# Small steps moved from GpSimd and ScalarE to VectorE in the third stage, with a new written order for all engines

## The chip, the cores and the metric

One core of a Trainium2 chip runs the whole program in one launch. The metric is the device time of one execution, in microseconds (us). The engines of the core that matter here are TensorE (PE in the profile, its weight loads PEld), VectorE (DVE), ScalarE (ACT), GpSimd (POOL) and SyncE (SP), which issues most of the transfers. Each runs its own instructions in the order in which they are written, and waits on semaphores that the others raise.

## The reference

A batch of 64 sequences x of 128 tokens by 128 features, with a context of 77 keys for each, goes through four layers. Each layer is a cross attention and then a feed-forward part, each added to x behind a layer norm. The change lies in one stage, which for each of the 64 elements computes this, all in float32 unless said:

```
z  = x_mid + moe0(x_mid)                      # the expert rows are fetched by index
x1: z += softmax(q k^T) v                     # 1 head, q from norm(z), k and v from the context
f1: h  = quant(norm(z))                       # round to 127 steps of the row's largest value
    h  = conv1d(h @ w1, 3 taps) + b           # 512 features
    u  = quant(silu(h)); z += u @ w2          # w1, w2 rounded to -1, 0, 1
x2: p  = softmax(sim(norm(z), context))       # 77 keys
    hq = p @ context; hc = softmax over the tokens of the row maxima, times norm(z)
    z += [n, hq, n*hq, n*hc] @ W_qv + b       # n = norm(z)
f2: xnT_all[:, e] = norm(z)^T                 # for the next stage
```

## The kernel before

The program is four parts, one behind the other. Part 1b has a loop over expert blocks and then the stage of the change, which the text calls the third stage: L1403 is its first VectorE instruction of an element, L1211 its last ScalarE one. It begins at 1463 us of the span and ends at 2042 us.

**Four chains.** Each element e passes through the chains x1, f1, x2 and f2 in turn. A chain is written as one Python generator for each engine, which yields at the end of every step. Steps have names, such as `f1.uq`, and one engine's step raises that engine's semaphore by one.

**The written order.** What an engine does next is fixed by a text, one for each engine: `ACT_C`, `DVE_C`, `PE_C` and `POOL_C`. `Order` reads `name@n` as "in turn p do this step for element p - n". So a turn holds each step once, for elements up to five or more apart, and in the steady part each turn finishes one element. The engines don't meet at the end of a turn; they only wait for each other's steps. A wait blocks everything that is written behind it on that engine.

**Steps of a norm.** VectorE computes the statistics (`stats`, L1390) and their mean and variance (`aggr`, L1393). GpSimd adds 1e-5 (`eps`, L1112) and raises to -0.5 (`rstd`, L1115). VectorE then subtracts and scales (`norm`, L1396). There are four norms in an element.

**Steps of f1.** VectorE finds the row's largest value and rounds (`amax`, `inv`, `scale`, `round`, `xq`, L1424 to L1436). TensorE transposes (`f1.T`, L1286), ScalarE copies out (`f1.xT`, L1170). TensorE then applies the three taps of the convolution, each a float32 product 512 columns wide, in the steps `f1.tap0`, `f1.tap1` (L1292) and `f1.z` (L1294), which also adds the bias row (L1295). The three steps stand apart in `PE_C`, with other steps between. ScalarE takes the tanh (L1175), VectorE makes silu, its largest value and the scale (`silu` L1440, `uamax` L1443, `uclip` L1446, `urec` L1449, `uscale` L1452 and L1453). ScalarE multiplies and adds the rounding constant (`f1.uround`, L1178), VectorE takes it off again (`f1.uq`, L1458). TensorE transposes the four quarters (`f1.uqT`, L1301), ScalarE copies (L1181), TensorE multiplies (`f1.down`, L1306), and VectorE adds to z (`f1.x`, L1461).

**Steps of x2.** Behind the norm, TensorE transposes (`x2.T`, L1315), ScalarE makes two copies (`x2.xT`, L1187 and L1188), TensorE computes the scores (`x2.S`, L1318 and L1319). VectorE takes the row's largest (`x2.max`, L1470) and the score of a row (`x2.score`, L1473). ScalarE takes the exponential (`x2.exp`, L1191), VectorE the reciprocal (`x2.rden`, L1476), ScalarE scales the probabilities (`x2.P`, L1194). TensorE transposes them and the scores (`x2.PT`, L1322 and L1323), ScalarE copies, VectorE takes the largest over the tokens (`x2.M`, L1479), TensorE spreads it to all rows (`x2.Mb`, L1326), VectorE negates (`x2.negM`, L1482), ScalarE takes the exponential (`x2.p`, L1200). TensorE computes hq and the sums (`x2.hq`, L1332 to L1334), ScalarE copies it (`x2.kT`, L1203), VectorE divides and multiplies (`rsum`, `hc`, `ehq`), ScalarE scales (`x2.feat`, L1206), TensorE makes the output (`x2.out`, L1339 and L1340), VectorE adds it (`x2.x`, L1493).

**Steps of x1.** TensorE: `x1.T` L1259, `x1.qkv` L1262 to L1265, `x1.S` L1270, `x1.PT` L1273, `x1.y` L1276; ScalarE copies or takes the exponential behind each.

SyncE loads z and the context of element e + 6 once `f2.xT` of element e is done (L1091), and GpSimd fetches the expert rows (L1123).

Of the kernel before, what the change touches and what calls it, by code (L numbers as in the profile page):

```python
# [25 lines left out]
ALU = mybir.AluOpType  # L26
ACT = mybir.ActivationFunctionType
# [6 lines left out]
BATCH, TOK, DIM = 64, 128, 128  # L34
# [17 lines left out]
LN_EPS = 1e-5  # L52
ROUND = float(1.5 * 2 ** 23)
# [74 lines left out]
def take_turns(steps, chains):  # L128
# [37 lines left out]
ACT_C = """  # L166
    x1.PT@1 x2.exp@4 x2.P@4 f1.uqT@3 x2.PT@4 x1.xT f2.xT@5 f1.tanh@2 x2.p@4 x1.qkv f1.xT@1 x2.kT@4 x2.xT@3 x1.exp
    x2.feat@4 f1.uround@2
"""
DVE_C = """  # L170
    f1.scale@2 x2.negM@5 f1.round@2 f1.xq@2 x2.norm@4 f1.silu@3 f1.uamax@3 f1.uclip@3 x1.max@1 x2.rsum@5 f1.urec@3
    x2.hc@5 f1.uscale@3 x2.ehq@5 x1.rden@1 x1.z x2.max@4 x1.stats x2.score@4 f1.uq@3 x1.aggr x2.x@5 x2.rden@4
    f2.stats@5 f2.aggr@5 x1.x@1 x1.norm f1.stats@1 f1.aggr@1 f2.norm@5 f1.x@3 x2.M@4 x2.stats@3 f1.norm@1 x2.aggr@3
    f1.amax@1 f1.inv@1
"""
PE_C = """
    x1.y@1 f1.uqT@3 f1.tap1@2 x2.PT@4 f1.down@3 x1.T f1.z@2 f2.T@5 x2.Mb@4 x1.qkv f1.T@1 x2.hq@4 x2.T@3 x1.S f1.tap0@1
    x2.S@3 x1.PT x2.out@4
"""
POOL_C = """  # L180
    f1.eps@5 f1.rstd@5 x2.eps@7 x2.rstd@7 in.gather x1.eps@3 x1.rstd@3 f2.eps@8 f2.rstd@8
"""
# [765 lines left out]
def part_1b(nc, d, shared):  # L948
# [6 lines left out]
    NB, NC = 6, 6  # L955
    LAST = BATCH - 1
    with ExitStack() as ctx:
        def sb(name, shape, dt=F32):
            return ctx.enter_context(nc.sbuf_tensor(name, shape, dt))
# [34 lines left out]
        minus_half = sb("minus_half1", [128, 1])  # L994
        round_col = sb("round_col1", [128, 1])
        ROWS = 65
# [29 lines left out]
        p_z = p_gv[1]  # L1026
# [69 lines left out]
        @block.gpsimd  # L1096
        def _(pool):
            nc.gpsimd.memset(minus_half[:], -0.5).then_inc(consts_done, 1)
            nc.gpsimd.memset(round_col[:], ROUND).then_inc(consts_done, 1)
            nc.gpsimd.memset(ones_bf[:], 1.0).then_inc(consts_done, 1)  # L1100
            nc.gpsimd.memset(row_bv[:], 0.0).then_inc(consts_done, 1)
            nc.gpsimd.memset(row_bq[:], 0.0).then_inc(consts_done, 1)
            nc.gpsimd.memset(row_bc[:], 0.0).then_inc(consts_done, 1)
            for s in range(NC):
                nc.gpsimd.memset(xqT[s][:], 0.0).then_inc(consts_done, 1)
            pool.wait_ge(consts_done, 6 + NC)

            def rstd(p):
                def chain(e):
                    s = e % NC  # L1110
                    pool.wait_ge(dve_done, DVE_M.value(f"{p}.aggr", e))
                    nc.gpsimd.tensor_scalar(col[s][:, 8:9], col[s][:, 7:8], LN_EPS, None, ALU.add).then_inc(pool_done, POOL_M.did(f"{p}.eps", e))  # L1112
                    yield
                    pool.wait_ge(pool_done, POOL_M.value(f"{p}.eps", e))
                    nc.gpsimd.tensor_tensor(col[s][:, 9:10], col[s][:, 8:9], minus_half[:], ALU.pow).then_inc(pool_done, POOL_M.did(f"{p}.rstd", e))  # L1115
                    yield
                return chain

            def gather(e):
                s = e % NC  # L1120
                if e >= NC:
                    pool.wait_ge(dve_done, DVE_M.value("x1.z", e - NC))
                nc.gpsimd.indirect_dma_start(ya[s][:], None, rows[:, :], bass.IndirectOffsetOnAxis(ap=slots[:, e:e + 1], axis=0)).then_inc(gathered[s], 16)  # L1123
                nc.gpsimd.memset(col[s][:, 47:48], 0.0).then_inc(pool_done, POOL_M.did("in.gather", e))
                yield

            for s in range(NB):
                pool.wait_ge(block_out[s], 16 * len(range(s, BLOCKS, NB)))
            go_through(POOL_M, {"in": gather, "x1": rstd("x1"), "f1": rstd("f1"), "x2": rstd("x2"), "f2": rstd("f2")})

        @block.scalar
        def _(act):
# [34 lines left out]
            def f1(e):  # L1167
                s, r = e % NC, e % 3
                act.wait_ge(pe_done, PE_M.value("f1.T", e))
                nc.scalar.copy(xqT[s][:, 1:1 + TOK], p_t[:, 128:256]).then_inc(act_done, ACT_M.did("f1.xT", e))  # L1170
                yield
                act.wait_ge(pe_done, PE_M.value("f1.z", e))
                if e >= 3:
                    act.wait_ge(dve_done, DVE_M.value("f1.uq", e - 3))
                nc.scalar.activation(u[r][:], p_z[:, e % 2, :], ACT.Tanh, scale=0.5).then_inc(act_done, ACT_M.did("f1.tanh", e))  # L1175
                yield
                act.wait_ge(dve_done, DVE_M.value("f1.uscale", e))
                nc.scalar.activation(u[r][:], u[r][:], ACT.Identity, scale=col[s][:, 19:20], bias=round_col[:]).then_inc(act_done, ACT_M.did("f1.uround", e))  # L1178
                yield
                act.wait_ge(pe_done, PE_M.value("f1.uqT", e))  # L1180
                nc.scalar.copy(uqT[r][:], p_u[:, 0:256].bitcast(BF16)).then_inc(act_done, ACT_M.did("f1.uqT", e))  # L1181
                yield

            def x2(e):
# [6 lines left out]
                nc.scalar.activation(prob[s][:], p_s[:, 128:128 + KEYS], ACT.Exp, bias=col[s][:, 16:17], accum_out=col[s][:, 17:18]).then_inc(act_done, ACT_M.did("x2.exp", e))  # L1191
                yield
                act.wait_ge(dve_done, DVE_M.value("x2.rden", e))
                nc.scalar.activation(prob[s][:], prob[s][:], ACT.Copy, scale=col[s][:, 18:19]).then_inc(act_done, ACT_M.did("x2.P", e))  # L1194
                yield
# [20 lines left out]
            act.wait_ge(weights_in, 16 * len(weight_loads))  # L1216
            act.wait_ge(consts_done, 6 + NC)
            act.wait_ge(setup_pe, 2)
# [4 lines left out]
        def _(pe):  # L1223
# [55 lines left out]
            def f1(e):  # L1279
# [9 lines left out]
                if e >= 2:  # L1289
                    pe.wait_ge(dve_done, DVE_M.value("f1.silu", e - 2))  # L1290
                for tap in range(2):
                    nc.tensor.matmul(p_z[:, e % 2, :], xqT[s][:, tap:tap + TOK], w_conv[:, tap, :], start=(tap == 0), stop=False).then_inc(pe_done, PE_M.did(f"f1.tap{tap}", e))  # L1292
                    yield
                nc.tensor.matmul(p_z[:, e % 2, :], xqT[s][:, 2:2 + TOK], w_conv[:, 2, :], start=False, stop=False)  # L1294
                nc.tensor.matmul(p_z[:, e % 2, :], ones_bf[:], row_bc[:], start=False, stop=True).then_inc(pe_done, PE_M.did("f1.z", e))  # L1295
# [14 lines left out]
            def x2(e):  # L1310
# [9 lines left out]
                yield  # L1320
                pe.wait_ge(act_done, ACT_M.value("x2.P", e))
                nc.tensor.transpose(p_s[0:KEYS, 256:384], prob[s][:], ident[:])  # L1322
# [33 lines left out]
            pe.wait_ge(weights_in, 16 * len(weight_loads))  # L1356
            pe.wait_ge(consts_done, 6 + NC)
            pe.wait_ge(setup_dve, 2)
# [14 lines left out]
        def _(dve):  # L1373
# [11 lines left out]
            def after(name, e):  # L1385
                dve.wait_ge(dve_done, DVE_M.value(name, e))

            def norm(p, e, dst):
                s = e % NC
                nc.vector.bn_stats(col[s][:, 0:6], z[s][:]).then_inc(dve_done, DVE_M.did(f"{p}.stats", e))  # L1390
                yield
                after(f"{p}.stats", e)
                nc.vector.bn_aggr(col[s][:, 6:8], col[s][:, 0:6]).then_inc(dve_done, DVE_M.did(f"{p}.aggr", e))  # L1393
                yield
                dve.wait_ge(pool_done, POOL_M.value(f"{p}.rstd", e))
                nc.vector.tensor_scalar(xn[s][:], z[s][:], col[s][:, 6:7], col[s][:, 9:10], ALU.subtract, ALU.mult).then_inc(dve_done, DVE_M.did(f"{p}.norm", e))  # L1396
                yield
# [20 lines left out]
            def f1(e):  # L1418
# [35 lines left out]
                yield  # L1454
                dve.wait_ge(act_done, ACT_M.value("f1.uround", e))
                if e >= 3:
# [7 lines left out]
            def x2(e):  # L1464
# [7 lines left out]
                after("x2.max", e)  # L1472
                nc.vector.tensor_scalar(c[:, 19:20], p_s[:, 206:207], c[:, 16:17], b_sim[:], ALU.subtract, ALU.add).then_inc(dve_done, DVE_M.did("x2.score", e))  # L1473
                yield
                dve.wait_ge(act_done, ACT_M.value("x2.exp", e))
                nc.vector.reciprocal(c[:, 18:19], c[:, 17:18]).then_inc(dve_done, DVE_M.did("x2.rden", e))  # L1476
                yield
                dve.wait_ge(act_done, ACT_M.value("x2.PT", e))
# [60 lines left out]
            dve.wait_ge(weights_in, 16 * len(weight_loads))  # L1539
            dve.wait_ge(consts_done, 6 + NC)  # L1540
            flat = w_dn1[:].rearrange("p k n -> p (k n)")
# [757 lines left out]
```

## Time and profile before

| what | value |
|---|---|
| median of 3 runs | 3565.73 us (3564.32 to 3566.94) |
| the profiled execution's own time | 3564.32 us |
| its span, first to last instruction | 3562.5 us |
| mean granted TensorE clock over the span | 0.889 |
| third stage, first L1403 to last L1211 | 1463.4 to 2042 us |
| steady part, 1500 to 2000 us: share of time busy | PE 98%, DVE 95%, ACT 71%, POOL 51% |

A row of the profile page or of the trace gives a start and a duration in us, the engine, the line of the kernel, and the tiles. Matmuls are pipelined: their recorded ends are modelled, and the next one usually starts before the recorded end. An idle time in brackets names what ended it.

### The profile page before, as it was taken

The page shows a single profiled execution, that of the slowest core. Times are in us where ns is not written, and L with a number is a line of the kernel's source. Part 1 is how long each engine was busy: PE and PEld are TensorE (multiplying, and loading weights), DVE is VectorE, ACT ScalarE, POOL GpSimd, SP SyncE. Part 2 cuts the span into 40 slices and gives each one's busy share as a digit, 9 for nine tenths or more (in the row PEclk, how much of TensorE's full clock was granted, in tenths as well). Part 3 has the DMA queues.
Part 4 walks back from the last instruction along what each step waited for, and adds up shares of the span by engine and source line. Part 5 has one row for each costly group of instructions (what it writes and reads, how often), then busy time and mean ns, then how long its engine had stood idle before and what let it go on. Part 6 is the DMA issues. An engine that isn't in the chain of part 4 may idle for free. (4 is left out here: it accounts for less than half of the span.)

```text
span 3562.5 us, 79771 instructions
## 1 busy us (share of the span) xinstructions
PE 3039.9 (85%) x28490; PEld 2167.2 (61%) x28490; DVE 2634.5 (74%) x7259; ACT 2375.1 (67%) x6529; POOL 839.1 (24%) x1436
## 2 busy tenths in 40 slices
PE   6999999999998599699999767554588888888887
PEld 5666666666666366467776533234476676767666
DVE  2777777777776244699999667883788888888885
ACT  2888998998997255377777502310688788887885
POOL 0232232233232000255555200000112122121221
PEclk9999999999998599799999878777788888888887
DMA  1011111111110111011111000002000000000000
GB/s 42 17 35 30 30 34 31 30 31 34 30 30 24 61 43 43 27 34 34 34 34 35 18 10 0 0 21 85 3 13 12 13 12 13 13 11 14 11 14 8
DMA packets 173530, 90.20 MB, mean 25 GB/s; under 512 B 43971, under 2 KB 169541, under 8 KB 173156
## 3 DMA queue, kind: packets, MB, share of 16 engines
q1 hardware_dynamic: 160612, 72.67, 7.4%
q0 software_dynamic: 4096, 8.40, 0.7%
q8 instruction: 229, 3.75, 0.5%
q10 hardware_dynamic: 8448, 4.20, 0.4%
q14 instruction: 145, 1.19, 0.1%
HBM read 42.86 MB, written 42.34 MB: 24 GB/s over the span
## 5 line engine op out<-in xcount | busy, mean ns | idle before, releaser
L2152 DVE TENSOR_TENSOR th<-tf 128x2048 f32<-128x2048 f32 x256 | 585.1, 2288 | 46.2 <-PE p_rho L2054 38.1
L1999 ACT ACTIVATE th<-th 128x2048 f32<-128x2048 f32 x256 | 488.9, 1911 | 0.2 <-DVE th L2152 0.2
L2054 PE MATMUL p_rho<-th,w_row 128*32 128x128 f32 x8192 | 321.8, 306 | 56.8 <-ACT th L1999 56.8
L2054 PEld LDWEIGHTS p_rho<-th,w_row 128*32 128x32 f32 x8192 | 240.7, 122 | 95.9 <-ACT th L1999 63.5
L594 ACT ACTIVATE probf<-fs,colf 128x128 f32<-128x128 f32 x1024 | 278.7, 385 | 4.7 <-DVE colf L890 1.4
L565 ACT ACTIVATE prob<-prob,col 128x77 f32<-128x77 f32 x1024 | 269.8, 355 | 6.7 <-DVE col L845 6.6
L2010 ACT ACTIVATE tl<-tf 128x128 f32<-128x128 f32 x832 | 255.9, 395 | 0.0
L1665 PE MATMUL acc<-xnT_all,wT 128*128 x384 | 196.7, 675 | 62.6 <-ACT stage L1705 34.0
L2115 PE MATMUL p_f<-w_exp,xm 128*128 128x128 f32 x1024 | 238.7, 427 | 0.0
L2115 PEld LDWEIGHTS p_f<-w_exp,xm 128*128 128x128 f32 x1024 | 222.1, 329 | 6.6
L1950 POOL TENSOR_SCALAR colf<-colf 128x1 f32<-128x1 f32 x64 | 16.4, 256 | 790.0 <-DVE colf L2134 790.0
L1665 PEld LDWEIGHTS acc<-xnT_all,wT 128*128 128x128 f32 x384 | 82.0, 218 | 175.0 <-issue 168.8
L890 DVE TENSOR_REDUCE colf<-fs 128x8 f32<-128x1024 f32 x128 | 156.8, 1225 | 27.2 <-PE fs L732 24.6
L841 DVE TENSOR_TENSOR prob<-xs,bias 128x616 f32<-128x616 f32 x128 | 101.6, 794 | 77.8 <-PE fp L743 61.2
L599 ACT COPY probTf<-fp 128x1024 f32<-128x1024 f32 x128 | 132.8, 1037 | 29.5 <-PE fp L743 29.5
L1115 POOL TENSOR_TENSOR col<-col,minus_half 128x1 f32<-128x1 f32 x256 | 146.5, 572 | 21.3
L729 PE MATMUL fs<-kblkf,qTf 32*128 32x512 f32 x512 | 148.1, 655 | 0.0
L492 POOL TENSOR_TENSOR colc<-colc,minus_half 128x1 f32<-128x1 f32 x64 | 35.0, 546 | 467.9 <-DVE colc L912 461.2
L743 PE MATMUL fp<-ident,probf 128*128 128x128 f32 x1024 | 140.8, 283 | 3.1 <-ACT xncT L544 1.8
L688 PE MATMUL xp<-ident,prob 128*77 128x128 f32 x1024 | 142.2, 283 | 0.3 <-DVE x L831 0.3
L1379 DVE SCALAR_TENSOR_TENSOR hb<-tb,p_gv 128x512 f32<-128x512 f32 x67 | 46.1, 688 | 126.3 <-ACT tb L1139 126.3
L1292 PE MATMUL p_gv<-w_conv,xqT 128*128 128x512 f32 x256 | 139.4, 626 | 0.0
(421 smaller groups left out, 8154.7 us busy)
## 6 DMA issues: line engine op xcount, KB each, us to landing
rows<-zeros SPq DMA_DIRECT2D x64, 256.0 KB, 2.5
cxT<-in_ctxT SPq DMA_DIRECT2D x128, 38.5 KB, 2.0
xb<-rows SPq DMA_DIRECT2D x67, 64.0 KB, 1.8
rows<-yb SPq DMA_DIRECT2D x67, 64.0 KB, 1.6
x<-in_x SPq DMA_DIRECT2D x64, 64.0 KB, 1.8
x_mid<-x SPq DMA_DIRECT2D x64, 64.0 KB
z<-x_mid SPq DMA_DIRECT2D x64, 64.0 KB
x_next<-z SPq DMA_DIRECT2D x64, 64.0 KB, 1.5
```

What stands on the lines that cost most here:

```text
L565: last = nc.scalar.activation(scores, scores, ACT.Exp, bias=col0[s][:, 16 + HALF * hf + h:17 + HALF * hf + h])
L594: last = nc.scalar.activation(probf[s][:, hf, h * TOK:(h + 1) * TOK], fs[:, h // GROUP, (h % GROUP) * TOK:(h % GROUP + 1) * TOK], ACT.Exp, ...
L688: last = nc.tensor.transpose(xp[0:KEYS, h // GROUP, (h % GROUP) * TOK:(h % GROUP + 1) * TOK], prob0[s][:, hf, h * KEYS:(h + 1) * KEYS], id ...
L729: nc.tensor.matmul(fs[:, b, :], qTf[s][g0:g0 + GROUP * HDIM, :], kblkf[s][g0:g0 + GROUP * HDIM, :, :], start=True, stop=False, tile_positi ...
L890: nc.vector.tensor_reduce(colf[s][:, 16 + HALF * hf:16 + HALF * (hf + 1)], fs[:].rearrange("p b (h k) -> p (b h) k", h=GROUP), X_AXIS, ALU ...
L1115: nc.gpsimd.tensor_tensor(col[s][:, 9:10], col[s][:, 8:9], minus_half[:], ALU.pow).then_inc(pool_done, POOL_M.did(f"{p}.rstd", e))
L1665: last = nc.tensor.matmul(acc[n][:, k, :], wT[:, m, k * CH:(k + 1) * CH], xnT_all[:, bass.ds((r * 2 + n) * TTILE, TTILE)], start=True, sto ...
L1999: nc.scalar.activation(b[:], b[:], ACT.Tanh).then_inc(act_done, ACT_L.did(f"t{c}.tanh", e))
L2010: last = nc.scalar.activation(tl[r][:, k, :], tf[s][:, FEAT:FEAT + TOK], ACT.Tanh, bias=tf[s][:, CHUNKS * KT + k:CHUNKS * KT + k + 1])
L2054: last = nc.tensor.matmul(p_rho[r][ROWS * b:ROWS * (b + 1), 0:TOK], w_row[:, ROWS - 1 - a:2 * ROWS - 1 - a], tanh[:, k, :], start=(a == 0) ...
L2115: last = nc.tensor.matmul(p_f[:, 256:256 + DIM], xm[r][:, n, :], w_exp[:, n, :], start=False, stop=(n == MOE3 - 1))
L2152: nc.vector.tensor_tensor(th[i % NT][:], tf[s][:, n * KT:(n + 1) * KT].unsqueeze(2).to_broadcast([128, KT, TOK]), tf[s][:, FEAT:FEAT + TOK ...
```

## The change

It moves three kinds of step and writes all four orders of this stage anew.

- `eps` of the four norms goes from GpSimd to VectorE, as a step of its own behind `aggr`.
- `f1.uround` goes from ScalarE to VectorE, right ahead of `f1.uq`.
- `x2.P` goes from ScalarE to VectorE.
- `x2.score` becomes two VectorE steps, `x2.smax` and `x2.score`.
- The taps of the convolution become one step of TensorE: `f1.tap0` and `f1.tap1` are gone, and `f1.z` issues all three taps and the bias.
- `ACT_C`, `DVE_C`, `PE_C` and `POOL_C` are new.
- The constant tile `round_col` is not needed, with its memset and one count in `consts_done`.

```diff
 """
 F2_BEHIND = 3
 ACT_C = """
-    x1.PT@1 x2.exp@4 x2.P@4 f1.uqT@3 x2.PT@4 x1.xT f2.xT@5 f1.tanh@2 x2.p@4 x1.qkv f1.xT@1 x2.kT@4 x2.xT@3 x1.exp
-    x2.feat@4 f1.uround@2
+    x2.feat@5 f1.xT@2 x1.PT@1 f1.uqT@3 x2.exp@4 x2.PT@4 x1.xT f1.tanh@2 x2.p@4 x1.qkv x2.kT@4 f2.xT@5 x2.xT@3 x1.exp
 """
 DVE_C = """
-    f1.scale@2 x2.negM@5 f1.round@2 f1.xq@2 x2.norm@4 f1.silu@3 f1.uamax@3 f1.uclip@3 x1.max@1 x2.rsum@5 f1.urec@3
-    x2.hc@5 f1.uscale@3 x2.ehq@5 x1.rden@1 x1.z x2.max@4 x1.stats x2.score@4 f1.uq@3 x1.aggr x2.x@5 x2.rden@4
-    f2.stats@5 f2.aggr@5 x1.x@1 x1.norm f1.stats@1 f1.aggr@1 f2.norm@5 f1.x@3 x2.M@4 x2.stats@3 f1.norm@1 x2.aggr@3
-    f1.amax@1 f1.inv@1
+    f1.amax@2 x2.P@5 f2.norm@6 f1.inv@2 x1.norm@1 f1.x@4 x2.M@5 x2.stats@4 x2.aggr@4 f1.scale@2 x2.eps@4 x2.negM@5
+    f1.round@2 f1.silu@3 x2.norm@4 f1.uamax@3 x2.rsum@5 x1.max@1 x2.hc@5 f1.xq@2 f1.uclip@3 x2.ehq@5 f1.urec@3
+    x1.rden@1 f1.uscale@3 x2.max@4 f1.uround@3 f1.uq@3 x2.smax@4 x2.x@5 x1.x@1 f1.stats@1 x2.score@4 f1.aggr@1
+    f2.stats@5 f1.eps@1 x1.z f2.aggr@5 x1.stats f2.eps@5 x2.rden@4 x1.aggr f1.norm@1 x1.eps
 """
 PE_C = """
-    x1.y@1 f1.uqT@3 f1.tap1@2 x2.PT@4 f1.down@3 x1.T f1.z@2 f2.T@5 x2.Mb@4 x1.qkv f1.T@1 x2.hq@4 x2.T@3 x1.S f1.tap0@1
-    x2.S@3 x1.PT x2.out@4
+    x2.S@4 x1.PT@1 f1.T@2 x2.out@5 x1.y@1 f1.uqT@3 f1.z@2 x2.PT@4 f1.down@3 x1.T x2.Mb@4 x1.qkv f2.T@5 x2.hq@4 x2.T@3
+    x1.S
 """
 POOL_C = """
-    f1.eps@5 f1.rstd@5 x2.eps@7 x2.rstd@7 in.gather x1.eps@3 x1.rstd@3 f2.eps@8 f2.rstd@8
+    f1.rstd@2 f2.rstd@6 x1.rstd@1 x2.rstd@4 in.gather
 """
 ACT_D = """
     x3.exp@3 f3.kT@5 t3.tanh@2 x3.PT@3 t2.tanh@2 ta.tanh@1 f3.xT@4 t0.tanh@1 x3.xT x3.rho@2 f3.exp@4 x3.gate@3
...
-                    pool.wait_ge(dve_done, DVE_M.value(f"{p}.aggr", e))
-                    nc.gpsimd.tensor_scalar(col[s][:, 8:9], col[s][:, 7:8], LN_EPS, None, ALU.add).then_inc(pool_done, POOL_M.did(f"{p}.eps", e))
-                    yield
-                    pool.wait_ge(pool_done, POOL_M.value(f"{p}.eps", e))
+                    pool.wait_ge(dve_done, DVE_M.value(f"{p}.eps", e))
                     nc.gpsimd.tensor_tensor(col[s][:, 9:10], col[s][:, 8:9], minus_half[:], ALU.pow).then_inc(pool_done, POOL_M.did(f"{p}.rstd", e))
...
-                act.wait_ge(dve_done, DVE_M.value("f1.uscale", e))
-                nc.scalar.activation(u[r][:], u[r][:], ACT.Identity, scale=col[s][:, 19:20], bias=round_col[:]).then_inc(act_done, ACT_M.did("f1.uround", e))
...
-                act.wait_ge(dve_done, DVE_M.value("x2.rden", e))
-                nc.scalar.activation(prob[s][:], prob[s][:], ACT.Copy, scale=col[s][:, 18:19]).then_inc(act_done, ACT_M.did("x2.P", e))
...
-                for tap in range(2):
-                    nc.tensor.matmul(p_z[:, e % 2, :], xqT[s][:, tap:tap + TOK], w_conv[:, tap, :], start=(tap == 0), stop=False).then_inc(pe_done, PE_M.did(f"f1.tap{tap}", e))
-                    yield
-                nc.tensor.matmul(p_z[:, e % 2, :], xqT[s][:, 2:2 + TOK], w_conv[:, 2, :], start=False, stop=False)
+                for tap in range(3):
+                    nc.tensor.matmul(p_z[:, e % 2, :], xqT[s][:, tap:tap + TOK], w_conv[:, tap, :], start=(tap == 0), stop=False)
                 nc.tensor.matmul(p_z[:, e % 2, :], ones_bf[:], row_bc[:], start=False, stop=True).then_inc(pe_done, PE_M.did("f1.z", e))
...
-                pe.wait_ge(act_done, ACT_M.value("x2.P", e))
+                pe.wait_ge(dve_done, DVE_M.value("x2.P", e))
...
+                after(f"{p}.aggr", e)
+                nc.vector.tensor_scalar(col[s][:, 8:9], col[s][:, 7:8], LN_EPS, None, ALU.add).then_inc(dve_done, DVE_M.did(f"{p}.eps", e))
...
-                dve.wait_ge(act_done, ACT_M.value("f1.uround", e))
+                after("f1.uscale", e)
+                nc.vector.tensor_scalar(u[r][:], u[r][:], c[:, 19:20], ROUND, ALU.mult, ALU.add).then_inc(dve_done, DVE_M.did("f1.uround", e))
+                yield
+                after("f1.uround", e)
...
-                nc.vector.tensor_scalar(c[:, 19:20], p_s[:, 206:207], c[:, 16:17], b_sim[:], ALU.subtract, ALU.add).then_inc(dve_done, DVE_M.did("x2.score", e))
+                nc.vector.scalar_tensor_tensor(c[:, 18:19], c[:, 16:17], -1.0, p_s[:, 206:207], ALU.mult, ALU.add).then_inc(dve_done, DVE_M.did("x2.smax", e))
+                yield
+                after("x2.smax", e)
+                nc.vector.tensor_scalar(c[:, 19:20], c[:, 18:19], b_sim[:], None, ALU.add).then_inc(dve_done, DVE_M.did("x2.score", e))
                 yield
                 dve.wait_ge(act_done, ACT_M.value("x2.exp", e))
                 nc.vector.reciprocal(c[:, 18:19], c[:, 17:18]).then_inc(dve_done, DVE_M.did("x2.rden", e))
+                yield
+                after("x2.rden", e)
+                nc.vector.tensor_scalar(prob[s][:], prob[s][:], c[:, 18:19], None, ALU.mult).then_inc(dve_done, DVE_M.did("x2.P", e))
```

## Rows read from the trace of the kernel before

**Rows 1.** Timeline of VectorE: start us, us, engine, line, operation, tiles, count

```profile
1701.43 0.34 DVE L1461 SCALAR_TENSOR_TENSOR z<-p_ht,col,z 128x128 f32<-128x128 f32 x1
1701.69 0.27 DVE L1479 TENSOR_REDUCE col<-p_ht 1x1 f32<-1x128 f32 x1
...
1703.96 0.68 DVE L1440 SCALAR_TENSOR_TENSOR u<-u,p_gv 128x512 f32<-128x512 f32 x1
1704.67 0.69 DVE L1443 TENSOR_REDUCE col<-u 128x1 f32<-128x512 f32 x1
...
1709.87 0.34 DVE L1461 SCALAR_TENSOR_TENSOR z<-p_ht,col,z 128x128 f32<-128x128 f32 x1
```

**Rows 2.** Busy time by stretch: us, PE, PEld, DVE, ACT, POOL, PEclk, DMA, GB/s

```profile
1500.00:2000.00 500.00, 487.82 (x3200) 351.15 (x3200) 476.98 (x2250) 354.32 (x1245) 255.07 (x586) 1.00 0.13 33
```

**Rows 3.** Line L1549, same shape as the new f1.uround: ns min/median/max

```profile
L1549 DVE TENSOR_SCALAR w_up<-w_up,prep x1: 486/486/486, 1444.2 to 1444.2; 128x512 f32<-128x512 f32 x1
```

**Rows 4.** Groups by line, VectorE, 1500 to 2000 us: busy us, mean ns

```profile
L1433 DVE TENSOR_SCALAR xn<-xn,col 128x128 f32<-128x128 f32 x60 | 17.2, 287 | 0.0
...
L1446 DVE TENSOR_SCALAR col<-col 128x1 f32<-128x1 f32 x59 | 9.0, 153 | 2.1
```

**Rows 5.** The same, GpSimd

```profile
L1115 POOL TENSOR_TENSOR col<-col,minus_half 128x1 f32<-128x1 f32 x237 | 135.6, 572 | 19.7
```

**Rows 6.** Timeline of TensorE, columns as in rows 1

```profile
1700.55 0.27 PE L1322 MATMUL p_ht<-ident,prob 128*77 128x128 f32 x1
...
1700.76 0.39 PE L1306 MATMUL p_ht<-w_dn_q,uqT 128*128 128x128 bf16 x4
...
1701.11 1.02 PE L1294 MATMUL p_gv<-w_conv,xqT 128*128 128x512 f32 x2
...
1702.18 0.27 PE L1348 MATMUL p_io<-ident,xn 128*128 128x128 f32 x1
1702.39 0.38 PE L1326 MATMUL p_ht<-col,ones 1*128 1x1 f32 x2
...
1703.42 0.22 PE L1265 MATMUL p_gv<-row_bv,ones_bf 65*77 65x128 bf16 x1
...
1704.01 0.29 PE L1332 MATMUL p_io<-col,xn 128*128 128x1 f32 x2
...
1704.38 0.47 PE L1334 MATMUL p_io<-probT,cx 77*128 77x128 f32 x2
...
1704.98 1.07 PE L1292 MATMUL p_gv<-w_conv,xqT 128*128 128x512 f32 x2
1705.88 0.34 PE L1318 MATMUL p_ht<-cxT,qT 128*128 128x77 f32 x2
...
1706.55 0.46 PE L1339 MATMUL p_io<-w_qv,xnT 128*128 128x128 f32 x2
...
1707.85 0.39 PE L1301 MATMUL p_ht<-ident_bf,uq 128*128 128x128 bf16 x4
```

**Rows 7.** Timeline of ScalarE between x2.kT and x2.xT

```profile
1704.88 0.27 ACT L1203 COPY kT<-p_io 128x128 f32<-128x128 f32 x1 [0.31 <-PE p_io L1334]
1705.05 0.47 ACT L1187 ACTIVATE qT<-p_ht,sim_col 128x128 f32<-128x128 f32 x1
1705.40 0.27 ACT L1188 COPY xnT<-p_ht 128x128 f32<-128x128 f32 x1
```

**Rows 8.** Timeline of TensorE's weight loads

```profile
1705.72 0.35 PEld L1318 LDWEIGHTS p_ht<-cxT,qT 128*128 128x128 f32 x2 [0.51 <-ACT xnT L1188]
```

**Rows 9.** Busy time by stretch in the drain, columns as in rows 2

```profile
2008.00:2010.00 2.00, 2.00 (x13) 1.27 (x13) 1.93 (x9) 1.24 (x5) 0.00 (x0) 0.98 0.03 8
2010.00:2014.00 4.00, 4.00 (x19) 3.29 (x19) 1.85 (x8) 2.17 (x6) 0.49 (x2) 0.59 0.06 16
```

**Rows 10.** Timeline of TensorE in the drain

```profile
2016.80 0.38 PE L1332 MATMUL p_io<-col,xn 128*128 128x1 f32 x2 [0.73 <-ACT col L1200]
...
2018.61 0.45 PE L1318 MATMUL p_ht<-cxT,qT 128*128 128x77 f32 x2 [0.76 <-ACT xnT L1188]
```

More of the change, by code:

```diff
@@ L994, in part_1b @@
         minus_half = sb("minus_half1", [128, 1])
-        round_col = sb("round_col1", [128, 1])
         ROWS = 65
@@ L1098, in _ @@
             nc.gpsimd.memset(minus_half[:], -0.5).then_inc(consts_done, 1)
-            nc.gpsimd.memset(round_col[:], ROUND).then_inc(consts_done, 1)
             nc.gpsimd.memset(ones_bf[:], 1.0).then_inc(consts_done, 1)
@@ L1105, in _ @@
                 nc.gpsimd.memset(xqT[s][:], 0.0).then_inc(consts_done, 1)
-            pool.wait_ge(consts_done, 6 + NC)
+            pool.wait_ge(consts_done, 5 + NC)
             def rstd(p):
@@ L1191, in x2 @@
                 nc.scalar.activation(prob[s][:], p_s[:, 128:128 + KEYS], ACT.Exp, bias=col[s][:, 16:17], accum_out=col[s][:, 17:18]).then_inc(act_done, ACT_M.did("x2.exp", e))
-                yield
-                act.wait_ge(dve_done, DVE_M.value("x2.rden", e))
-                nc.scalar.activation(prob[s][:], prob[s][:], ACT.Copy, scale=col[s][:, 18:19]).then_inc(act_done, ACT_M.did("x2.P", e))
                 yield
@@ L1216, in _ @@
             act.wait_ge(weights_in, 16 * len(weight_loads))
-            act.wait_ge(consts_done, 6 + NC)
             act.wait_ge(setup_pe, 2)
@@ L1290, in f1 @@
                     pe.wait_ge(dve_done, DVE_M.value("f1.silu", e - 2))
-                for tap in range(2):
-                    nc.tensor.matmul(p_z[:, e % 2, :], xqT[s][:, tap:tap + TOK], w_conv[:, tap, :], start=(tap == 0), stop=False).then_inc(pe_done, PE_M.did(f"f1.tap{tap}", e))
-                    yield
-                nc.tensor.matmul(p_z[:, e % 2, :], xqT[s][:, 2:2 + TOK], w_conv[:, 2, :], start=False, stop=False)
+                for tap in range(3):
+                    nc.tensor.matmul(p_z[:, e % 2, :], xqT[s][:, tap:tap + TOK], w_conv[:, tap, :], start=(tap == 0), stop=False)
                 nc.tensor.matmul(p_z[:, e % 2, :], ones_bf[:], row_bc[:], start=False, stop=True).then_inc(pe_done, PE_M.did("f1.z", e))
@@ L1356, in _ @@
             pe.wait_ge(weights_in, 16 * len(weight_loads))
-            pe.wait_ge(consts_done, 6 + NC)
+            pe.wait_ge(consts_done, 5 + NC)
             pe.wait_ge(setup_dve, 2)
@@ L1476, in x2 @@
                 nc.vector.reciprocal(c[:, 18:19], c[:, 17:18]).then_inc(dve_done, DVE_M.did("x2.rden", e))
+                yield
+                after("x2.rden", e)
+                nc.vector.tensor_scalar(prob[s][:], prob[s][:], c[:, 18:19], None, ALU.mult).then_inc(dve_done, DVE_M.did("x2.P", e))
                 yield
@@ L1539, in _ @@
             dve.wait_ge(weights_in, 16 * len(weight_loads))
-            dve.wait_ge(consts_done, 6 + NC)
+            dve.wait_ge(consts_done, 5 + NC)
             flat = w_dn1[:].rearrange("p k n -> p (k n)")
```

## The prediction

> **What bounds the kernel now.** I read the busy time by stretch first, then the groups by line for the third stage, then the timelines of the engines over one turn, and last the drain of the stage. In the steady part VectorE is busy 477 us of 500 and TensorE 488 by its modelled ends, at a granted clock of 1.00; ScalarE and GpSimd have room [rows 2]. `f1.x` starts at 1701.43 and again at 1709.87, so a turn takes 8.44 us, and 2250 instructions in 500 us are 38 in a turn. All 38 rows of VectorE between those two [rows 1] show one pattern: an instruction that needs nothing starts 0.08 us before the recorded end of the one ahead (`x2.M`: 1701.69 against 1701.77), and one that needs its direct predecessor starts 0.03 after it (`uamax` behind `silu`: 1704.67 against 1704.64). The starts that come later than the first kind sum to 1.4 us. So VectorE has 7.0 us of work in a turn and 1.4 of pauses, nearly all behind its own steps. TensorE has the same kind of overlap, 0.16 to 0.17 (1704.98 + 1.07 against 1705.88), and its pauses in the turn are short [rows 6]. VectorE sets the pace, with TensorE close behind.
>
> **VectorE's part.** It gets seven instructions, 45 instead of 38. Each is its recorded time less the 0.08.
> - Four `eps`: the nearest row is a tensor_scalar on one column, 0.153 [rows 4], so 4 x 0.07 = 0.29.
> - `f1.uround`: the same operation on the same shape stands in the set-up at 0.486 [rows 3], so 0.41.
> - `x2.P`, 77 columns with a pointer scalar: between the 0.153 of one column and the 0.287 of 128 [rows 4], so 0.07 to 0.21; I take 0.20, near the 128.
> - `x2.score` split in two: one instruction more on one column, 0.07 to 0.2; I take 0.1.
> That is 1.0 us, and the work becomes 8.0. The new order puts other steps between most pairs that need each other. Three still stand directly behind what they need (`x2.aggr`, `f1.uq`, `f1.stats`), at 0.11 each, and a few short ones add 0.1. VectorE alone would turn in 8.4 us: the added work is paid with the old pauses, and nothing is gained or lost.
>
> **What is taken away.** ScalarE loses `uround` and `x2.P`, GpSimd loses `eps`. Both had room, so this is worth nothing in itself. A norm still goes to GpSimd and back: 0.15 for `eps`, about 0.1 to be seen, 0.57 for the power [rows 5], and 0.04 back, 0.85 in all. In the new order the `norm` steps come 0.8 us or more behind `eps`; the rest costs at most 0.05 each, and lies inside the slack found below. The loads still follow `f2.xT` by SyncE and come most of a turn ahead of `x1.z`: nothing. The memset and the count are in the set-up, behind other work: nothing.
>
> **TensorE's part.** Here the new order is written against the transfers between engines. All three taps stand in one block between `f1.uqT` and `x2.PT`, and `f1.down` stands behind both. I follow one turn from the start of `f1.uqT` to its next start, all at full clock.
> - `f1.uqT` to the first tap: 0.39 less 0.17, 0.22. Taps and bias: 0.90 twice, and 1.07 from the third to `f2.T`, 2.87 [rows 6]. Sum 3.09.
> - `x2.PT` 0.21, `f1.down` to its recorded end 0.39 [rows 6], 0.03 until VectorE sees it (as from 1704.85 to 1704.88 in rows 6 and 7). `f1.x` can start at 3.72.
> - `x2.M` is written behind `f1.x`: 0.26, then 0.27 for itself [rows 1], then 0.05 until TensorE takes it (1705.67 to 1705.72) [rows 7, 8]. `x2.Mb` starts at 4.30. Until there TensorE has only `x1.T` to do and stands for 0.65.
> - Behind `x2.Mb` are queued `x1.qkv`, `f2.T` and `x2.hq`: 1.03 and 0.06 to the end of `x1.qkv`, 0.11 for `f2.T`, 0.84 to the recorded end of `x2.hq` (1704.01 to 1704.85) [rows 6]. That is 6.34, and ScalarE has it at 6.37.
> - ScalarE: `x2.kT` 0.17 until the next, the now interposed `f2.xT` as much, `x2.xT` 0.62 (1705.05 to 1705.67), 0.05 back [rows 7, 8]. `x2.S` starts at 7.38. TensorE had done `x2.T` and `x1.S` by 6.47 and stands for 0.91. Before, the second half of the tap work lay over just this wait: `f1.tap0` runs from 1704.98 to 1705.88 [rows 6].
> - `x2.S` to `x2.out` 0.67, `x2.out` and `x1.y` to `f1.uqT` 1.30 [rows 6]. Sum 9.35.
> VectorE's way from `x2.S` to `f1.uqT` is no longer: at most 0.67, 0.27, 0.49, 0.03, 0.49 and 0.05, 2.00 against 1.97, where I take `x2.max` at `x2.M`'s time and `uq` at `uround`'s as upper bounds. So the loop of TensorE closes in 9.35 us, 0.91 more than now, and VectorE waits inside it. The first five turns fill the pipe and wait on single chains anyway; I leave them and the drain as they are (together within 5 us). That gives 58 turns x 0.91 = +53 us, against the profiled execution's 3564.3 us: 3617. That execution is 1.4 us under the median, which I let pass.
>
> **The clock.** A turn now has two stands of TensorE, 0.65 and 0.91 (0.5 and 0.75 by recorded ends), and only short products between them. The steady part never had that, and its clock is 1.00 [rows 2]. The drain has it: between pauses of 0.73 and 0.76 only short products run [rows 10]. There the granted clock drops to its lower level of 1.2 GHz twice. The first drop comes at the end of 2008 to 2010 and holds, by the means 0.98 and 0.59, for 0.1 + 3.3 = 3.4 us [rows 9]. A product then takes twice its time, so a drop costs up to 1.7 us, and it would fall on `x2.out` and the taps, on the path. I take 1.5. Between no turn and every turn I take every second one: +0.75, a turn of 10.1, and 58 x 1.66 = +96 us: 3660.
>
> The Trainium skill, "TensorE: Matmul & The Clock Gate", section "HAM oscillation — how this bites in real kernels", makes long idle gaps of TensorE the thing to avoid; by that rule stands under 1 us would cost no clock, and the sum would stay at 3617. The same page's section "A second HAM failure mode: psum-queue depth-cycling" says that frequent short idle times between groups of matmuls are enough to make the clock swing; by it the sum is 3660. The drain speaks for the second.
>
> **Rivals.**
> - *The clock holds.* The loop is as above and the clock stays at 1.00: 3617, with 3600 to 3630 for an error of 0.3 us in the loop. For it: every step comes from a row. Against it: the drain.
> - *The clock drops in every turn.* 9.35 + 1.7, 58 x 2.61 = +151: 3715.
> - *VectorE keeps the pace.* If TensorE's stands are shorter than I find, because `f1.down` or `x2.hq` end earlier against VectorE, the turn is VectorE's 8.4 plus cross waits of 0.1 to 0.5: 3568 to 3600. For it: VectorE is full and gets more work.
> - *No slower.* The new order hides all waits and VectorE's fixed pauses are its only ones. With `x2.P` and `smax` at their lower bounds the turn is 8.2 to 8.45: 3550 to 3567. It decides this way if TensorE's loop closes under 8.4, that is if both stands together are under 0.6 us instead of 1.56. Against it: the wait behind `f1.x` and `x2.M` can't shrink, since each is a handover that a row shows.
>
> **How the numbers follow.** The chances: clock drops in part of the turns 0.50 (3630 to 3690), clock holds 0.25, every turn 0.06, VectorE's pace 0.12, no slower 0.07. The time is that of the first, 3660. The range of 3600 to 3690 takes in the first two, 0.75, and the upper edge of the fourth; the first one alone has 3630 to 3690. A measurement can tell about 0.2% (7 us) from no change. Slower by more than that has 0.93, the same 0.03, faster 0.04.
>
> **What would show it.** In the steady part the turn, from `f1.x` to `f1.x`, should be 9.35 at full clock. TensorE should stand ahead of `x2.Mb` for a step of VectorE and ahead of `x2.S` for `x2.xT` of ScalarE, by about 0.5 and 0.75 us recorded. VectorE's busy time should fall below 90% though it does more, with a wait ahead of `f1.x`. `uround` should be 0.49. The clock should be 0.8 to 0.9 in the mean, with drops of 3.4 us. It is wrong if VectorE is still busy 95% or more (then its own work paces), or if the clock is 1.00 (then 3617).

## The result

| kernel | median us | lowest to highest | ratio to before, 95% interval |
|---|---|---|---|
| before, same chip and session | 3565.99 | 3564.32 to 3566.94 | 1 |
| changed | 3682.66 | 3680.53 to 3686.89 | 1.033 (1.0311 to 1.0347) |

The change costs 117 us. The forecast was 3660 with a range to 3690: right in direction, in mechanism and in the length of a turn at full clock, and 23 us short in the sum.

The busy time by stretch of the changed kernel, with the columns of [rows 2]:

```profile
1500.00:1600.00 100.00, 90.10 (x518) 64.64 (x519) 86.48 (x441) 48.68 (x184) 32.82 (x58) 0.91 0.09 25
...
1500.00:2100.00 600.00, 544.61 (x3148) 398.57 (x3149) 517.09 (x2628) 292.86 (x1112) 198.19 (x350) 0.90 0.11 28
```

VectorE does more and is busy for less: 517.1 of 600 us, 86%, where it was 95% [rows 2]. TensorE falls from 98% to 91%, and its granted clock from 1.00 to 0.90. Nothing is full any more: the engines wait for each other in a loop.

`f1.x` is now L1452. Its starts in the VectorE timeline of the changed kernel:

```profile
1744.04 0.35 DVE L1452 SCALAR_TENSOR_TENSOR z<-p_ht,col,z 128x128 f32<-128x128 f32 x1
...
1753.39 0.35 DVE L1452 SCALAR_TENSOR_TENSOR z<-p_ht,col,z 128x128 f32<-128x128 f32 x1
...
1762.73 0.35 DVE L1452 SCALAR_TENSOR_TENSOR z<-p_ht,col,z 128x128 f32<-128x128 f32 x1
...
1775.39 0.35 DVE L1452 SCALAR_TENSOR_TENSOR z<-p_ht,col,z 128x128 f32<-128x128 f32 x1 [1.65 <-PE p_ht L1291]
```

Two turns of 9.35 and 9.34 us, then one of 12.66, in which VectorE waits 1.65 us for `f1.down` (L1291). Of the 63 turns 36 are of the first kind (9.34 or 9.35), 11 take 10.97 or 10.98 and 11 take 12.4 to 12.7; five others, most of them at the ends of the stage, fit none of these. Before, 58 of the 63 took 8.43 to 8.47.

TensorE's timeline from 1740 to 1753, the rows that answer to [rows 6] and [rows 8]:

```profile
1740.32 0.39 PE L1286 MATMUL p_ht<-ident_bf,uq 128*128 128x128 bf16 x4
...
1743.97 0.33 PE L1246 MATMUL p_gv<-ident,xn 128*128 128x128 f32 x1
1744.64 0.38 PE L1311 MATMUL p_ht<-col,ones 1*128 1x1 f32 x2 [0.34 <-DVE col L1476]
...
1746.71 0.45 PE L1257 MATMUL p_gv<-kT,qT 128*128 128x77 f32 x2
1747.71 0.45 PE L1303 MATMUL p_ht<-cxT,qT 128*128 128x77 f32 x2 [0.56 <-ACT xnT L1179]
...
1749.67 0.39 PE L1286 MATMUL p_ht<-ident_bf,uq 128*128 128x128 bf16 x4
1749.90 2.79 PE L1279 MATMUL p_gv<-w_conv,xqT 128*128 128x512 f32 x6
...
1752.97 0.38 PE L1291 MATMUL p_ht<-w_dn_q,uqT 128*128 128x128 bf16 x4
```

Both stands are where the forecast put them: ahead of `x2.Mb` (L1311) for `x2.M` on VectorE (L1476), and ahead of `x2.S` (L1303) for `x2.xT` on ScalarE (L1179). The `f1.uqT` of the turn before starts at 1740.32. Counted from it, `f1.x` starts at 3.72 (1744.04), `x2.Mb` at 4.32 (1744.64), `x2.S` at 7.39 (1747.71), and the next `f1.uqT` at 9.35. The forecast had 3.72, 4.30, 7.38 and 9.35.

The clock in the long turn, again by stretch:

```profile
1766.00:1768.00 2.00, 1.60 (x8) 1.60 (x9) 1.63 (x11) 0.96 (x6) 0.00 (x0) 0.61 0.41 105
1768.00:1770.00 2.00, 2.00 (x11) 1.93 (x11) 0.76 (x4) 0.42 (x2) 0.00 (x0) 0.50 0.00 0
1770.00:1772.00 2.00, 2.00 (x8) 1.24 (x8) 1.65 (x11) 0.90 (x3) 0.36 (x1) 0.50 0.11 33
1772.00:1774.00 2.00, 2.00 (x4) 0.76 (x3) 1.74 (x11) 0.00 (x0) 1.35 (x3) 0.68 0.00 0
```

The clock is at its lower level for 1.56 + 2 + 2 + 1.28 = 6.8 us, twice the length of the drop that the drain of before had shown [rows 9]. It falls just behind the stand ahead of `x2.S`, and TensorE runs the output products and half the taps at half speed.

Where the time went, by `f1.x` in the traces: from the first to the last it took 532.4 us before and 644.3 after, +112. Of this the loop at full clock is 63 x 0.91 = 57, and the other 55, by difference, are the clock. The first `f1.x` comes 8 us later (1498.1 against 1490.3). The way from the last `f1.x` to the end of the stage is the same.

### The profile page after: what moved, and what is told of

Read it like the earlier page. It is cut to its first block and busy times, and to the rows that moved or that the text cites. A ratio compares the mean times of both kernels' runs of the same rounds, so it can differ in the third digit from the quotient of the medians.

```text
span 3683.3 us, 79834 instructions
## 1 busy us (share of the span) xinstructions
PE 3112.4 (85%) x28490; PEld 2223.3 (60%) x28490; DVE 2687.1 (73%) x7707; ACT 2309.9 (63%) x6401; POOL 778.5 (21%) x1179
## 5 line engine op out<-in xcount | busy, mean ns | idle before, releaser
L1279 PE MATMUL p_gv<-w_conv,xqT 128*128 128x512 f32 x384 | 199.6, 661 | 0.0
L568 ACT COPY probT<-xp 77x1024 f32<-77x1024 f32 x128 | 131.0, 1023 | 7.3 <-PE xp L687 7.3
```

## The experiments

Each kernel ran beside the kernel before on the same chip. A turn is from `f1.x` to `f1.x` in the VectorE timeline, and "at full clock" is the length that most of the turns without a drop of the clock have. The orders are shown in part.

| kernel | median us | ratio to before, 95% | turn at full clock | mean turn |
|---|---|---|---|---|
| changed | 3682.7 | 1.033 (1.0311 to 1.0347) | 9.35 | 10.23 |
| changed, stands filled | 3633.6 | 1.0193 (1.0178 to 1.0209) | 9.43 | 9.45 |
| changed, `f2.xT` earlier | 3689.4 | 1.035 (1.0334 to 1.0366) | 9.23 | 10.24 |
| changed, taps apart | 3681.4 | 1.0327 (1.0309 to 1.0344) | 10.02 | 10.24 |
| before, one block of taps | 3690.4 | 1.0346 (1.0328 to 1.0365) | 9.72 | 10.39 |
| before, `eps` on VectorE | 3588.3 | 1.0051 (1.0033 to 1.0069) | 8.83 | 8.84 |
| before, `uround` on VectorE | 3586.7 | 1.0057 (1.0039 to 1.0075) | 8.80 | 8.80 |
| all moves, new order | 3625.4 | 1.0164 (1.0149 to 1.018) | 8.76 | 9.69 |
| all moves, new order, filled | 3587.2 | 1.0055 (1.0037 to 1.0073) | 8.76 | 8.80 |
| no moves, new order | 3550.7 | 0.9961 (0.9947 to 0.9975) | 8.20 | 8.20 |

The mean turn is that of the ninth to the 55th of the 63 turns. It is read from one execution of each kernel; that of "all moves, new order" took 3634.4 us, 9 more than the median.

**Is it the clock? Filling the stands.**

```
# x1.T, behind its waits
+ nc.tensor.matmul(p_a[:, 0:192], ident[:], w_conv[:, 0, 0:192], start=True, stop=True)
# x1.S, behind the product
+ if e >= 3:
+     pe.wait_ge(dve_done, DVE_M.value("f1.x", e - 3))
+     for n in range(2):
+         nc.tensor.matmul(p_u[:, 0:192], ident[:], w_conv[:, 0, 0:192], start=True, stop=True)
```

> The changed kernel with idle products in TensorE's two stands: one of 192 columns ahead of x1.T, two of 192 columns behind x1.S, into parts of PSUM that nobody reads. Results are unchanged. My theory (the loop of handovers is 9.35 us and the rest of the lengthening, 0.88 us in the mean turn, is the clock): the clock stays at 1.00, nearly every turn is 9.35 to 9.5 us, and the time is 3683 - 62 x 0.8 = 3633 us, 3625 to 3640. Rival, the long turns come from VectorE or from the loop itself: more work on TensorE makes it no faster, 3683 us or more.

Measured 3633.6. TensorE gets more work and the kernel is 49 us faster. Its busy time by stretch and two starts of `f1.x`:

```profile
1700.00:1800.00 100.00, 99.80 (x634) 72.95 (x633) 94.67 (x478) 51.68 (x201) 37.34 (x66) 1.00 0.11 30
```

```profile
1702.68 0.35 DVE L1457 SCALAR_TENSOR_TENSOR z<-p_ht,col,z 128x128 f32<-128x128 f32 x1
1712.11 0.35 DVE L1457 SCALAR_TENSOR_TENSOR z<-p_ht,col,z 128x128 f32<-128x128 f32 x1
```

The clock is 1.00 and the turns are 9.43. I put the 0.08 over 9.35 down to the filling itself, 5 us in all. So the clock's share of the loss is shown by taking it away: 3682.7 - 3633.6 = 49 us, or 54 without the cost of the filling, beside the 55 found above. The other 66 to 68 us are the loop, those 5 us of filling, and a first `f1.x` that comes 5 us late. The rival falls.

**Is `x2.xT` on the loop? `f2.xT` earlier.**

```
 ACT_C:
-  x1.qkv x2.kT@4 f2.xT@5 x2.xT@3
+  x1.qkv f2.xT@5 x2.kT@4 x2.xT@3
```

> The changed kernel with f2.xT ahead of x2.kT on ScalarE, not between x2.kT and x2.xT. My theory (x2.hq, x2.kT, f2.xT, x2.xT, x2.S is on the loop that closes the turn): turns at full clock take 9.35 - 0.17 = 9.18 us. The mean turn follows only if the share of turns with a drop stays as it is: 3672 us; if drops become more frequent it stays at 3683. Rival, VectorE's own work paces: turns at full clock stay at 9.35 us.

```profile
1702.36 0.35 DVE L1452 SCALAR_TENSOR_TENSOR z<-p_ht,col,z 128x128 f32<-128x128 f32 x1
1711.59 0.35 DVE L1452 SCALAR_TENSOR_TENSOR z<-p_ht,col,z 128x128 f32<-128x128 f32 x1
...
1723.91 0.35 DVE L1452 SCALAR_TENSOR_TENSOR z<-p_ht,col,z 128x128 f32<-128x128 f32 x1 [1.48 <-PE p_ht L1291]
```

The turn at full clock is 9.23, 0.12 shorter: the step is on the loop, and VectorE's own work does not pace, though 0.05 less came than was counted. The median is no better, 3689.4: the mean turn is 10.24, as it was. Away from the ends of the stage 22 turns have a drop, as in the changed kernel, but 17 of them are of the long sort, 12.3 us or more, where it was 11: the drops took the gain back. A small repair of the order is worth nothing while the clock swings.

**Is it the moved work or the order? All moves, another order.** Same steps on the same engines; the three taps are three steps again, and the orders are new. The core of it:

```
 PE_C:
+  f1.tap0@3 f1.down@4 f1.tap1@3 x2.PT@5 x1.T@1 f1.z@3 x2.Mb@5 f2.T@6 x1.qkv@1 x2.hq@5 x2.T@4 x1.S@1
+  x2.S@4 f1.T@2 x1.PT@1 x2.out@5 x1.y@1 f1.uqT@3
```

> The changed kernel's steps on the changed kernel's engines, with the taps as three steps again and an order written anew so that TensorE's handovers lie under taps. My theory (the order and the block of taps made the turn long, the moved work costs VectorE only 8.4 us in a turn): 8.5 to 8.65 us a turn, clock 1.00, 3565 + 62 x 0.13 = 3573 us, 3568 to 3582. Rival, the work moved to VectorE is itself the cause: a turn of 9.2 us or more, 3610 us or more.

Measured 3625.4: my forecast missed, and the time lies where the rival had it, but not for the rival's reason. The turn is 8.76 us at full clock, so the moved work does not force 9.35. But in about half of the turns, 33 of 63, it is 10.26 or a little more. TensorE's timeline of one of these, and the clock in it:

```profile
1800.37 0.38 PE L1314 MATMUL p_ht<-col,ones 1*128 1x1 f32 x2
...
1802.51 0.45 PE L1258 MATMUL p_gv<-kT,qT 128*128 128x77 f32 x2
1803.28 0.51 PE L1306 MATMUL p_ht<-cxT,qT 128*128 128x77 f32 x2 [0.33 <-ACT xnT L1180]
...
1804.42 0.64 PE L1327 MATMUL p_io<-w_qv,xnT 128*128 128x128 f32 x2
...
1807.08 1.08 PE L1280 MATMUL p_gv<-w_conv,xqT 128*128 128x512 f32 x2
```

```profile
1804.00:1806.00 2.00, 2.00 (x11) 2.00 (x12) 1.47 (x7) 0.84 (x4) 0.00 (x0) 0.50 0.00 0
```

There is one pause, of 0.33 us, and yet the clock is at its lower level behind it, and the output products take 0.64 instead of 0.46 and 0.39. All three taps are still close together, and from `x2.Mb` at 1800.37 to the next tap at 1807.08 only short products run. I had looked at pauses alone.

**The same order, filled.** Two idle products of 160 columns behind `x1.S`:

```
+ if e >= 3:
+     pe.wait_ge(dve_done, DVE_M.value("f1.x", e - 3))
+     for n in range(2):
+         nc.tensor.matmul(p_u[:, 0:160], ident[:], w_conv[:, 0, 0:160], start=True, stop=True)
```

> The kernel with the moved steps and the order written anew, and in addition two idle products of 160 columns behind x1.S, where TensorE stands 0.6 us for x2.xT. The run without them had turns of 8.76 us at full clock and of 10.26 with a drop. My theory (the rest of its loss is the clock, which drops for the run of short products between the taps and the next tap): the clock stays at 1.00, all turns are 8.76 to 8.85 us, 3565 + 62 x 0.34 = 3586 us, 3582 to 3594. Rival, the long turns come from the order and not from the clock: 3620 us or more.

```profile
1700.00:1800.00 100.00, 99.76 (x655) 72.07 (x654) 95.46 (x513) 56.94 (x214) 40.37 (x70) 1.00 0.12 32
```

Measured 3587.2 against the 3586 expected, at a clock of 1.00. Most turns are 8.76; some of 9.0 to 9.4 stand outside the forecast, and the mean is 8.80. With the order repaired and the clock held, the kernel is 21 us over before, 0.3 us a turn, and VectorE is full again, 95% busy. That is with the best order that I had for the moves. Against the best that I had without them (3550.7 us and 8.20, the last experiment) the moves cost some 36 us and 0.6 us a turn, the idle products included.

**Each part alone, in the order of before.** The block of taps:

```
 PE_C:
-  x1.y@1 f1.uqT@3 f1.tap1@2 x2.PT@4 f1.down@3 x1.T f1.z@2
+  x1.y@1 f1.uqT@3 x2.PT@4 f1.down@3 x1.T f1.z@2
...
-  x1.S f1.tap0@1
+  x1.S
```

> The kernel before with one part of the change alone: the three taps and the bias as one step of TensorE, f1.z, at the place of f1.z. Nothing is moved to VectorE. My theory (the block of taps uncovers TensorE's handovers and bares a long run of short products): turns at full clock of 9.5 to 9.8 us, drops of the clock, a mean turn of 10.2 us or more, 3565 + 62 x 1.8 = 3677 us, 3640 to 3690. Rival, the block costs nothing while VectorE has its old work: 8.44 us and 3566 us.

Measured 3690.4, just over the 3690 that I gave as the upper edge, and 3.5% over before, with a turn of 9.72 at full clock. No work is moved, no engine gets more to do, and it costs as much as the whole change:

```profile
1686.14 0.34 DVE L1459 SCALAR_TENSOR_TENSOR z<-p_ht,col,z 128x128 f32<-128x128 f32 x1
...
1695.87 0.34 DVE L1459 SCALAR_TENSOR_TENSOR z<-p_ht,col,z 128x128 f32<-128x128 f32 x1
```

```profile
1700.00:1800.00 100.00, 91.83 (x522) 65.07 (x522) 79.06 (x372) 58.13 (x207) 41.46 (x96) 0.90 0.10 28
```

VectorE is at 79%, TensorE's clock at 0.90. `eps` and `uround`:

```
# eps alone; DVE_C has x1.eps, f1.eps, x2.eps and f2.eps each directly behind its aggr
+ after(f"{p}.aggr", e)
+ nc.vector.tensor_scalar(col[s][:, 8:9], col[s][:, 7:8], LN_EPS, None, ALU.add)...
# uround alone; DVE_C: f1.uround@3 f1.uq@3
+ after("f1.uscale", e)
+ nc.vector.tensor_scalar(u[r][:], u[r][:], c[:, 19:20], ROUND, ALU.mult, ALU.add)...
```

> The kernel before with one part alone: the four eps steps on VectorE, each directly behind its aggr. My theory (0.07 us each where the next instruction needs nothing, and a pause of 0.11 behind aggr, less what the norm gets back): 8.7 to 8.9 us a turn, 3580 to 3594 us. Rival, VectorE's pauses swallow small work: 8.44 us and 3566 us.

> The kernel before with one part alone: f1.uround on VectorE, directly ahead of f1.uq. My theory: 0.41 us of work and 0.11 of pause, less the 0.09 for which f1.uq waited for ScalarE: 8.44 + 0.43 = 8.87 us a turn, 3592 us, 3585 to 3598. Rival, the handover to ScalarE that it saves pays for it: 8.44 to 8.6 us, 3566 to 3576.

3588.3 and 3586.7, turns of 8.83 and 8.80 where 8.7 to 8.9 and 8.87 were expected. Both rivals fall. In the second, the row of the moved operation and its follower:

```profile
1705.95 0.47 DVE L1453 TENSOR_SCALAR u<-u,col 128x512 f32<-128x512 f32 x1
1706.46 0.43 DVE L1458 TENSOR_SCALAR uq<-u 128x512 bf16<-128x512 f32 x1
```

0.51 from start to start: 0.40 of work (0.477 as recorded, less 0.08) and a pause of 0.11 behind a step that the next one needs.

The kernel with `eps` alone shows one thing more. Its TensorE waits in nearly every turn for VectorE's `xq`, about as long as in the longer stand of the changed kernel, and its clock stays at 1.00:

```profile
1705.18 0.33 PE L1283 MATMUL p_io<-ident,xn 128*128 128x128 f32 x1 [0.55 <-DVE xn L1436]
```

```profile
1700.00:1800.00 100.00, 93.94 (x614) 67.49 (x613) 95.52 (x477) 67.34 (x237) 38.22 (x69) 1.00 0.12 33
```

Its taps are spread: behind this stand the next one starts at 1706.32, the other two at 1709.41 and 1710.92. So a stand of 0.55 us alone does not bring the clock down.

**The block undone in the changed kernel.**

```
 PE_C:
-  f1.uqT@3 f1.z@2 x2.PT@4 f1.down@3 x1.T
+  f1.uqT@3 f1.tap0@2 f1.tap1@2 x2.PT@4 f1.down@3 x1.T f1.z@2
```

> The changed kernel with the block of taps undone and nothing else: taps 0 and 1 between f1.uqT and x2.PT, the third tap and the bias behind f1.down and x1.T. My theory (all four orders are written for the block; VectorE reaches x2.P only 2.5 us behind f1.uqT, so x2.PT can't use the place that comes free, and the third tap now stands ahead of x2.Mb): turns at full clock of 9.5 to 9.8 us, drops go on, 3680 us or more. Rival, the block alone is the fault and its undoing frees the changed kernel as far as its own order allows: turns of 8.8 us or less, 3600 us or less.

```profile
1706.81 1.94 PE L1279 MATMUL p_gv<-w_conv,xqT 128*128 128x512 f32 x4
1709.56 0.33 PE L1309 MATMUL p_ht<-ident,prob 128*77 128x128 f32 x1 [0.82 <-DVE prob L1475]
```

Measured 3681.4, no better, and the turn at full clock is 10.02, longer than the 9.5 to 9.8 that I gave. The taps end 0.8 us before `x2.PT` can run: it waits for `x2.P`, which VectorE, with its longer turn, reaches too late. TensorE stands for longer than in the changed kernel, 0.82 and 0.56 us, and is busy only 87%, yet its clock falls more seldom: 0.97 in the mean of 1500 to 2000 us, with a drop in 7 turns away from the ends of the stage. In the order of before the block is the cause of the loss. In the changed order undoing it alone repairs nothing; that this is because the other three orders were written for it is my reading, and no run shows it by itself.

**No moves, a better order.** The kernel before, with all four orders written anew and nothing else. The VectorE text:

```
+  f1.round@2 x2.norm@4 f1.xq@2 f1.silu@3 f1.uamax@3 x1.max@1 x2.rsum@5 f1.uclip@3 x2.hc@5 f1.urec@3 x2.ehq@5
+  f1.uscale@3 x1.z x2.max@4 x1.stats x2.score@4 x1.aggr f1.uq@3 x2.x@5 x2.rden@4 f2.stats@5 x1.rden@1
+  f2.aggr@5 x1.x@1 x1.norm f1.stats@1 f1.aggr@1 f1.x@3 f2.norm@5 x2.stats@3 x2.M@4 x2.aggr@3 f1.norm@1
+  f1.amax@1 x2.negM@4 f1.inv@1 f1.scale@1
```

> The kernel before, nothing moved, with an order written anew in which fewer VectorE steps stand directly behind the one they need and TensorE's handovers lie under taps. My theory (VectorE paces the kernel before, with 7.0 us of work and 1.4 of pauses behind its own steps): pauses shrink to 1.0, a turn of 8.1 to 8.2 us, 3565 - 62 x 0.3 = 3546 us, 3542 to 3552. Rival, TensorE (98% busy in the profile) is the bound already: 8.44 us a turn and 3566 us.

```profile
1702.29 0.32 DVE L1461 SCALAR_TENSOR_TENSOR z<-p_ht,col,z 128x128 f32<-128x128 f32 x1
...
1710.49 0.32 DVE L1461 SCALAR_TENSOR_TENSOR z<-p_ht,col,z 128x128 f32<-128x128 f32 x1
```

Measured 3550.7, 0.4% under before (0.9947 to 0.9975): the turn is 8.20, the upper edge of what was expected, and the median is 5 us above the 3546 but inside its range. It is faster than both kernels, if by little. So part of the pauses of before could be had back without moving anything, and TensorE was not yet the bound at 8.44 us.

## Why the prediction was right, and where it fell short

- **What bounds the kernel before.** Right, though the same sum over all 38 rows, in ns, gives 7.1 us of work and 1.3 of pauses where I had 7.0 and 1.4. VectorE sets the pace with pauses behind its own steps: fewer such neighbours gave 8.20 (no moves, new order), and work added in that order came through at 0.39 (`eps`) and 0.36 us (`uround`).
- **VectorE's part.** The sizes held: `uround` 0.477 to 0.486 as recorded, `x2.P` 0.253 where I took 0.28, `eps` 0.143. So did their sum: the recorded times of a turn in the changed kernel, each less 0.08, come to 7.97 us where I had 8.0. The 8.4 us for VectorE alone was low, and by the pauses: I gave them 0.4 us, and the best order that I tried has 7.84 us of work and 0.92 of pauses in its turn of 8.76, at a VectorE busy 95%. Whether 8.4 can be reached wasn't shown.
- **What is taken away.** Nothing contradicts it: the two steps that were moved alone, `eps` and `uround`, gave no time back. No run takes work from ScalarE or GpSimd without giving it to VectorE, so the zero is not shown by itself. No wait of VectorE for a load is in the trace of the changed kernel.
- **TensorE's loop.** Right: 9.35 us forecast, 9.34 or 9.35 measured in 36 of 63 turns, both stands at the places and times given. Their recorded lengths were 0.34 and 0.56 us where I gave 0.5 and 0.75: `x1.T` and `x1.S` start later than I placed them (`x1.S` at 1746.71, behind the copies of `x1.qkv`, a wait that I had left out). They end inside the stands, so the sum was untouched.
- **The clock.** Right in kind, small in size. The term was 0.75 us in the mean turn; the trace gives 10.23 - 9.35 = 0.88. I took one drop of 3.4 us in every second turn at 1.5. Away from the ends of the stage a drop was in 22 turns, and half of these held for 6.8 us and cost 3.1 to 3.3. The count of every second turn was a choice between bounds, so that the term came out near is in part luck: fewer drops than I took, but longer ones. The reason, two stands with only short products between them, fits this kernel and is too narrow. The order with one pause of 0.33 us loses its clock too, and the kernel with `eps` alone keeps it through a stand of 0.55 us. What those that lose it have in common is the long run of short products; no run varies that with the stands held fixed, so this much is argued.
- **Fill and number of turns.** Wrong, by 8 us and by five turns. I left the first five turns at the old pace; they took the new one, and the first `f1.x` came 8 us late. Why it is late stays open. With 63 turns, 0.88 for the clock and 8 for the fill, the same sum gives 63 x 1.79 + 8 = 121 us, where the spans differ by 120.8.
- **The page's two rules.** The Trainium skill, "TensorE: Matmul & The Clock Gate", section "HAM oscillation — how this bites in real kernels", ties the loss to long idle gaps; here the clock fell with stands of 0.34 and 0.56 us, and the measurement decides. Its section "A second HAM failure mode: psum-queue depth-cycling", on frequent short idle times between groups of matmuls, is nearer: the trace of the changed kernel agrees with it. But the kernel with `eps` alone has a stand of 0.55 us in nearly every turn at a clock of 1.00, so that short idle times were not enough there.
- **The rivals.** "The clock holds" is what the filled kernel shows, 3633.6 where the sum had 3617: its 63 turns took 9.46 in the mean where the sum had 58 longer ones of 9.35, 12 us, and its first `f1.x` came 5 us late. "VectorE keeps the pace" and "no slower" fall with VectorE at 86%. "The clock drops in every turn", 3715, falls with 36 turns at 9.34 or 9.35.

## What to carry to other kernels

In a hand-written order, walk one turn from handover to handover, with start-to-start times from the trace, before counting what any engine gains or loses: here all engines got slack and the kernel got slower. Long products are the cover for handovers, and in these runs the orders that spread them over the turn also kept TensorE's clock best; don't bunch them even where little pauses. When the granted clock is under 1.00 in a steady part, idle products in the stands are a quick test of how much it costs, and sometimes a repair.

## What the runs showed of the hardware

- The clock drops in a run of short products, with a single pause of 0.33 us (all moves, new order), and stays at 1.00 through a stand of 0.55 us in nearly every turn (`eps` alone). In the steady part of these kernels it stays at its lower level for 3.4 or 6.8 us at a time.
- Three kernels whose turns at full clock are 9.23, 9.35 and 10.02 us have the same mean turn, 10.24, 10.23 and 10.24: the number and the length of the drops (in 22, 22 and 7 turns) make up the difference. So the time didn't answer to small changes of the order (3689, 3683 and 3681 us). What ties it to that value is open; the mean of the block alone in the old order is 10.39.
- On VectorE an instruction on one column costs 0.07 us from start to start if the next needs nothing (L1485 at 1705.61, the next at 1705.68, before), and 0.19 if the next needs it (L1427 at 1702.79, L1430 at 1702.98). For `uround` it is 0.51 if the next needs it; without that, 0.40 is my estimate, its recorded time less the overlap of 0.08.
